# The second scatter's row tags: written by GpSimd ahead of its transfers, or by ScalarE among its gelus

## The chip, the cores and the metric

The program runs on one core of one Trainium2 chip. The metric is the device time of one execution in microseconds (us). The core has TensorE (PE, with its weight loads PEld), VectorE (DVE), ScalarE (ACT), GpSimd (POOL), and SyncE (SP), which only starts transfers. GpSimd also starts transfers, and writes their descriptors itself.

## What is computed

64 images of 3 x 196 x 196 become 14 x 14 patch tokens and one class token, and 32 text tokens are added, so 229 tokens of 128 numbers an image:

```
h = concat([cls; patches @ W + b] + pos, emb2[hash2] + emb3[hash3] + emb4[hash4])
h = h + gau(layernorm(h))          # gated attention unit inside an image
t = layernorm(h)                   # all 64 x 229 tokens
shared = sum over 2 experts: gelu(t @ sw1.T + sb1) @ sw2.T + sb2
cw     = softmax(t @ gate_w.T + gate_b), kept at its two largest of 8 entries
routed = sum over the two chosen experts e: cw[e] * (gelu(t @ rw1[e].T + rb1[e]) @ rw2[e].T + rb2[e])
out = h + shared + routed
```

## The kernel before, in words

Every engine has its own in-order program; the order is written out by hand and engines meet at semaphores. Images are taken in pairs, 32 of them (PAIRS). A pair has four chunks of at most 117 rows (CHUNKS), so a buffer of a pair is 128 partitions x 4 chunks x 130 numbers (ROW): 128 values, then two numbers of tag, the row's number in the table of results and its weight.

1. Embedding and attention, pair by pair. For each pair the normed rows t go to DRAM (x2r_dram as rows, x2t_dram as columns), and GpSimd scatters each row a first time, to the slot of its first expert in slots_dram: four indirect transfers a pair (`scatter_rows` of the first program, L429 to L439).
2. The shared experts of the first 18 pairs (EARLY_PAIRS), in step with the second scatter. Pairs 0 and 1 are run while stage 1 ends. For each pair TensorE does eight up products (L1155 to L1157), ScalarE eight gelus (`gelu`, L1163) and one copy of the result (`copy_out`, L1207), VectorE four casts to 16 bits (L1172), four subtracts for the low half (L1174, both inputs in SBUF) and one accumulation (L1223), TensorE the down products (L1196 to L1198). VectorE also works out the tables of the routed tiles between its pairs.
3. Beside it the second scatter. The weight of a row's second expert is known only when all rows have their logits, so the rows are read back: SP's `load_rows(i)` (L1355) loads pair i's rows into one of four buffers (rows_s, ROWS_BUFS), once the buffer's scatter of four pairs ago has landed. ScalarE's `tag_rows(i)` (L1487 to L1490) waits for the load and writes the 2 tag numbers of all 4 chunks, 128 x 8 numbers copied from tag_2nd, between two gelus: two a pair, behind the third and the seventh gelu, the first one ahead of pair 2. GpSimd's `scatter_rows(i)` (L1428 to L1436) waits for `tagged` and starts four indirect transfers. Before its first group GpSimd has finished the first scatter and four small set-up operations.
4. Routed experts: 122 tiles of 256 slots. SP waits until all 32 groups are scattered (L1403) before it loads the first tile (L1376); TensorE transposes it (L1734) and multiplies, and GpSimd scatters the results to y_dram (L1444).
5. The shared experts of the other 14 pairs, beside the sums of the two routed results of each row, and the output.

Line L401 to L406, in stage 1, is the text gather: GpSimd copies three hash columns into a small buffer, waits for that copy's own semaphore, and starts an indirect gather.

Of the kernel before, what the change touches and what calls it, by code (L numbers as in the profile page):

```python
# [27 lines left out]
ACT = mybir.ActivationFunctionType  # L28
# [10 lines left out]
PAIRS = IMGS // 2  # L39
# [5 lines left out]
HID = 128  # L45
# [1181 lines left out]
def experts_and_combine(nc, keep, done, bank, acc, w_hi, w_lo, b1, ident, top8, slot_2nd, tag_2nd, region_at, next_at, ones, b2, shared_col,  # L1227
                        x_cols, row_bufs, x2t_dram, x2r_dram, slots_dram, y_dram, out):
    LAG, AHEAD = 2, 2
    ROWS_BUFS, TILE_BUFS, Y_BUFS, Y_TILES = 4, 8, 5, 8  # L1230
    assert TILES <= NCH
    with ExitStack() as ctx:
# [3 lines left out]
        def sem(name):  # L1236
            return keep.enter_context(nc.semaphore(name))
# [25 lines left out]
        rows_s = row_bufs  # L1263
# [15 lines left out]
        centred, exps, tags_up, tables_up = sem("centred"), sem("exps"), sem("tags_up"), sem("tables_up")  # L1279
        scratch_up, scaled, filled = sem("scratch_up"), sem("scaled"), sem("filled")  # L1280
        rows_in = [sem(f"rows_in{n}") for n in range(ROWS_BUFS)]
        scattered = [sem(f"scattered{n}") for n in range(ROWS_BUFS)]
        tagged = sem("tagged")
# [26 lines left out]
        def reaches(t, n):  # L1310

            return not (isinstance(t, int) and t < n)
# [27 lines left out]
        def of_expert(table, at, unit, n, chosen):  # L1340

            return table[:, at:at + (EXPERTS - 1) * unit + n][:, bass.ds(chosen, n)]

        def tiles(eng, step):

            for t in range(TILES):
                step(t, t % 8, t // 4)
# [73 lines left out]
        def gpsimd(pool):  # L1421
            pool.memset(fill[:, :, :], 0.0).then_inc(filled, 1)
            pool.wait_ge(filled, 1)
            pool.memset(fill[:, :, HID:HID + 1], UNUSED).then_inc(filled, 1)
            pool.iota(tile_no[:, :], pattern=[[1, TILES]], base=0, channel_multiplier=0,
                      allow_small_or_imprecise_dtypes=True).then_inc(set_up, 1)
            pool.memset(zeros[:, :], 0.0).then_inc(set_up, 1)
            def scatter_rows(i):  # L1428
                b = i % ROWS_BUFS
                pool.wait_ge(tagged, i + 1)  # L1430
                for c in range(4):
                    m = CHUNKS[c % 2][1]
                    pool.indirect_dma_start(  # L1433
                        out=slots_dram, in_=rows_s[0:m, b, c, :], in_offset=None,
                        out_offset=bass.IndirectOffsetOnAxis(ap=slot_2nd[0:m, 4 * i + c:4 * i + c + 1], axis=0)
                    ).then_inc(scattered[b], 16)  # L1436

            def scatter_y(t):
                s = t % Y_TILES
                pool.wait_ge(row_set, t + 1)  # L1440
                pool.wait_ge(y_ready, t + 1)
                for c in range(TILE_CH):

                    pool.indirect_dma_start(  # L1444
                        out=y_dram, in_=y_sb[:, s, c, :], in_offset=None,
                        out_offset=bass.IndirectOffsetOnAxis(ap=y_row[:, s, c:c + 1], axis=0),
                        bounds_check=2 * TOKENS - 1, oob_is_err=False).then_inc(y_out[s], 16)

            def sum_y(i):
                b = i % Y_BUFS  # L1450
                pool.wait_ge(y_in[b], 32 * (i // Y_BUFS + 1))
                for c, (at, n) in enumerate(CHUNKS):
                    pool.dma_start(y[0:n, b, :, c, 0:HID], y_v[i, at:at + n, :, HID:], accum_op=ALU.add).then_inc(summed[b], 16)  # L1453

            for i in range(PAIRS):
                scatter_rows(i)
            pool.wait_ge(tables_up, 3)
            pool.memset(scratch[:, :], 0.0).then_inc(scratch_up, 1)
            for t in range(TILES):
                scatter_y(t)  # L1460
            for i in range(PAIRS):
                sum_y(i)
# [18 lines left out]
        def scalar(act):  # L1481
            act.wait_ge(centred, 1)
            act.activation(expd, expd, ACT.Exp).then_inc(exps, 1)
            for parity in range(2):
                act.wait_ge(done.t_out[parity], 16 * PAIRS // 2)

            def tag_rows(i, b):  # L1487

                act.wait_ge(rows_in[b], 4 * (i - b) + 16)
                act.activation(rows_s[:, b, :, HID:], tag_2nd[:, bass.ds(4 * i, 4), :], ACT.Copy).then_inc(tagged, 1)  # L1490

            def pair(i):

                half = {2: (None, 1)}.get(i, (2 * i - 4, 2 * i - 3))
                for f in range(NG):
                    early.gelu(act, i, f)
                    n = half[f // 4] if f % 4 == 2 else None
                    if n is not None and n < PAIRS:
                        tag_rows(n, n % ROWS_BUFS)
                early.copy_out(act, i - 1)  # L1500
                if i + 2 < EARLY_PAIRS:
                    early.load(act, i + 2, i % 2)

            act.wait_ge(tags_up, 1)
            tag_rows(0, 0)
            for i in range(2, EARLY_PAIRS):
                pair(i)

            def columns(t, s8):
                act.wait_ge(x_tr, t + 1)  # L1510
                if reaches(t, 4):
                    act.wait_ge(up_done, 2 * (t - 3))
                act.activation(xT[:, s8 % 4, 0, :], tr_bank[s8 % 2][:, 0:TILE], ACT.Copy).then_inc(x_hi, 1)

            def out_y(t, s8):

                act.wait_ge(down_done, t + 1)
                if reaches(t, Y_TILES):
                    act.wait_ge(y_out[s8], 2 * TILE_CH * (t - s8))
                for c in range(TILE_CH):  # L1520
                    last = act.activation(y_sb[:, s8, c, :], down_bank[s8 % 2][:, c * HID:(c + 1) * HID], ACT.Copy,  # L1521
                                          scale=rows[:, s8, c, HID + 1:HID + 2])
                last.then_inc(y_ready, 1)

            def gelu(t, s8, e, half):
                act.wait_ge(up_done, 2 * t + half + 1)
                if reaches(t, 2):
                    act.wait_ge(hid_ready, t - 1)
                for f in (2 * half, 2 * half + 1):
                    act.activation(gel[:, s8 % 2, f, :], up_bank[s8 % 2][half][:, (f % 2) * TILE:(f % 2 + 1) * TILE],  # L1530
                                   ACT.Gelu, bias=of_expert(b1, SHARED * NF + f, NF, 1, e)).then_inc(gel_ready, 1)

            def step(t, s8, four):
                if s8 % 4 == 0:
                    experts.load(four)
                e = experts.of(s8 % 4, NF)
                gelu(t, s8, e, 0)
                gelu(t, s8, e, 1)
                if not (isinstance(t, int) and t + AHEAD >= TILES):
                    columns(t + AHEAD, (s8 + AHEAD) % 8)  # L1540
                if reaches(t, LAG):
                    out_y(t - LAG, (s8 - LAG) % 8)

            experts = Experts(act)
            act.wait_ge(tables_up, 3)
            for t in range(AHEAD):
                columns(t, t)
            early.copy_out(act, EARLY_PAIRS - 1)
            act.wait_ge(early.hid_ready, NJ * EARLY_PAIRS)
            tiles(act, step)  # L1550

            out_y(TILES - 2, (TILES - 2) % 8)
            act.wait_ge(hid_ready, TILES)

            def scale_y(i):

                act.wait_ge(summed[i % Y_BUFS], 32 * (i // Y_BUFS + 1))
                for c in range(4):
                    part = y[:, i % Y_BUFS, c // 2, c % 2, 0:HID]
                    last = act.activation(part, part, ACT.Copy, scale=weight_1st[:, 4 * i + c:4 * i + c + 1])  # L1560
                last.then_inc(scaled, 1)

            for k in range(LATE_PAIRS):
                for f in range(NG):
                    late.gelu(act, k, f)
                    if k == 0 and f == 3:
                        out_y(TILES - 1, (TILES - 1) % 8)
                    if f % 4 == 3:
                        due = combined(k)
                        for i in due[:len(due) // 2] if f == 3 else due[len(due) // 2:]:  # L1570
                            scale_y(i)
                if k > 0:
                    late.copy_out(act, k - 1)
                if k + 2 < LATE_PAIRS:
                    late.load(act, k + 2, k % 2)
            for i in range(PAIRS - 2, PAIRS):
                scale_y(i)
            for img in range(2):
                late.copy_out(act, LATE_PAIRS - 1, img)
# [312 lines left out]
```

## Time and profile before

| what | us |
|---|---|
| median of 3 runs (1309.06 to 1318.32) | 1314.39 |
| the profiled execution, its own time | 1308.16 |
| its span from first to last instruction | 1306.4 |
| PE busy | 1206.5 (92%) |
| DVE busy | 987.9 (76%) |
| POOL busy | 861.9 (66%) |
| ACT busy | 823.0 (63%) |

Some 2 us of the profiled execution lie around its span. Busy shares are means over stages with different limits. "issue" is time in which an engine waited for nothing that the profile shows; an arrow names what ended an idle time.

### The profile page before, as it was taken

Reading aid. Unit: us, or ns where it says so; the run is one execution under the profiler, and the core shown is the slowest. Engines: PE = TensorE matmul, PEld = TensorE weight load, DVE = VectorE, ACT = ScalarE, POOL = GpSimd, SP = SyncE. Lnnn points to the kernel's source line nnn. Section 1 sums busy time; section 2 is a strip of 40 time slices with the busy share of each in tenths; the row PEclk is TensorE's granted clock in tenths of the full one; section 3 lists DMA queues with packets and bytes.
Section 4 is the critical chain, followed back from the end, with each engine's and each line's share of the span. In section 5 each row is a group of like instructions: output and inputs, shape, how many; then the busy total and the mean of one; then the engine's idle time right before and its main releaser. Section 6 shows DMA issues by size and latency. Waiting matters only on the chain.

```text
span 1306.4 us, 32973 instructions
## 1 busy us (share of the span) xinstructions
PE 1206.5 (92%) x9758; PEld 911.9 (70%) x9758; DVE 987.9 (76%) x2605; ACT 823.0 (63%) x1966; POOL 861.9 (66%) x820
## 2 busy tenths in 40 slices
PE   5999999999999998799879569999999999989998
PEld 2778777777777776444445258989889898845445
DVE  5788888888888887688667447777777777759887
ACT  2565566656565665464445247778777777757786
POOL 5336766666667654587778746677678888774554
PEclk9999999999999999899989889999999999999999
DMA  6333343343334312233443223333333333248997
GB/s 172 99 106 115 119 123 120 120 133 125 122 130 133 123 60 82 75 107 110 119 132 107 70 78 85 86 88 87 83 84 86 84 86 87 70 89 172 186 190 153
DMA packets 137276, 143.57 MB, mean 110 GB/s; under 512 B 21628, under 2 KB 116473, under 8 KB 137108
## 3 DMA queue, kind: packets, MB, share of 16 engines
q1 hardware_dynamic: 96084, 93.91, 24.8%
q0 software_dynamic: 36992, 40.97, 13.7%
q10 hardware_dynamic: 4032, 6.57, 1.9%
q8 instruction: 90, 1.47, 0.5%
q14 instruction: 78, 0.64, 0.2%
HBM read 86.37 MB, written 55.96 MB: 109 GB/s over the span
## 4 chain that ended last, share of the span: by engine, by line
PE 38%; POOL 32%; issue 22%; DMA 3%; DVE 2%; ACT 1%; SPq 0%; POOLq 0%; ACTq 0%; DVEq 0%
POOL slots_dram L1433 10%; POOL slots_dram L436 8%; PE bank L1767 4%; PE bank L1744 4%; PE bank L1768 4%; PE bank L1769 4%; PE bank L1746 4%; PE bank L1745 4%; POOL rstd L467 3%; DMA scratch<-y_dram 3%; POOL rstd L473 2%; PE bank L1734 2%; POOL emb L406 2%; POOL w_lo L426 2%; PE bank L1196 1%
## 5 line engine op out<-in xcount | busy, mean ns | idle before, releaser
L1444 POOL DMA_INDIRECT y_dram<-y_sb,y_row x244 | 287.6, 1179 | 112.4 <-issue 69.5
L1530 ACT ACTIVATE gel_all<-bank,b 128x256 f32<-128x256 f32 x488 | 192.8, 470 | 46.2 <-PE bank L1746 45.6
L1163 ACT ACTIVATE gel_all<-bank,b 128x458 f32<-128x458 f32 x256 | 154.0, 639 | 75.4 <-PE bank L1157 50.7
L1433 POOL DMA_INDIRECT slots_dram<-row_bufs,slot_2nd x128 | 149.1, 1165 | 38.9 <-issue 38.6
L1767 PE MATMUL bank<-w_hi,hid_all 128*128 x976 | 172.5, 220 | 0.4
L1768 PE MATMUL bank<-w_lo,hid_all 128*128 x976 | 169.7, 219 | 0.0
L1769 PE MATMUL bank<-w_hi,hid_all 128*128 x976 | 169.7, 219 | 0.0
L1657 DVE CAST hid_all<-gel_all 128x1024 f16<-128x1024 f32 x122 | 85.0, 697 | 99.5 <-ACT gel_all L1530 99.5
L436 POOL DMA_INDIRECT slots_dram<-row_bufs,slot_1st x128 | 132.8, 1038 | 38.6 <-issue 38.3
L1659 DVE TENSOR_TENSOR hid_all<-gel_all,hid_all 128x1024 f16<-128x1024 f32 x122 | 149.5, 1225 | 4.2
L1174 DVE TENSOR_TENSOR hid_all<-gel_all,hid_all 128x916 f16<-128x916 f32 x128 | 142.4, 1113 | 4.4
L1744 PE MATMUL bank<-xT_r,w_hi 128*128 128x256 f16 x488 | 133.4, 273 | 8.8 <-issue 6.5
L1172 DVE CAST hid_all<-gel_all 128x916 f16<-128x916 f32 x128 | 85.0, 664 | 68.8 <-ACT gel_all L1163 68.5
L1745 PE MATMUL bank<-xT_r,w_hi 128*128 128x256 f16 x488 | 133.1, 273 | 0.0
L1746 PE MATMUL bank<-xT_r,w_lo 128*128 128x256 f16 x488 | 133.1, 273 | 0.0
L918 PE MATMUL bank<-xin,tokw 126*128 126x392 f32 (+1 forms) x320 | 115.3, 509 | 9.9 <-DMA tokw<-in_tokw_rest 9.9
L1453 POOL DMA_DIRECT2D scratch<-y_dram x64 | 79.3, 2120 | 57.9 <-DMA scratch<-y_dram 57.4
L1026 PE MATMUL bank<-kern,v_sb 117*128 117x229 f32 (+1 forms) x512 | 111.8, 361 | 0.8 <-ACT v_sb L827 0.8
L1026 PEld LDWEIGHTS bank<-kern,v_sb 117*128 117x128 f32 (+1 forms) x512 | 94.6, 190 | 23.6 <-issue 12.7
L1767 PEld LDWEIGHTS bank<-w_hi,hid_all 128*128 128x128 f16 x976 | 95.3, 98 | 10.0 <-issue 7.6
L1155 PE MATMUL bank<-x_cols,w_hi 128*128 128x458 f16 x256 | 92.6, 362 | 10.0 <-ACT gel_all L1163 10.0
L1521 ACT ACTIVATE y_sb<-bank,rows_r 128x128 f32<-128x128 f32 x244 | 76.2, 363 | 38.3 <-PE bank L1769 37.8
(183 smaller groups left out, 3109.9 us busy)
## 6 DMA issues: line engine op xcount, KB each, us to landing
xin<-in_xmain SPq DMA_DIRECT2D x32, 771.8 KB
rows_r<-slots_dram SPq DMA_DIRECT2D x122, 130.0 KB
x2r_dram<-row_bufs SPq DMA_DIRECT2D x32, 260.0 KB, 2.7
row_bufs<-x2r_dram SPq DMA_DIRECT2D x32, 260.0 KB, 2.8
x2t_dram<-x2T SPq DMA_DIRECT2D x32, 229.0 KB, 3.0
x_cols<-x2t_dram ACTq DMA_DIRECT2D x28, 229.0 KB, 3.0
wstage<-in_ffn_w SPq DMA_DIRECT2D x32, 160.0 KB, 2.3
xin<-in_xrest SPq DMA_DIRECT2D x32, 128.6 KB
```

The lines of the kernel that those rows point to most:

```text
L436: pool.indirect_dma_start(out=slots_dram, in_=rows_1st[0:m, buf, c, :], in_offset=None, out_offset=bass.IndirectOffsetOnAxis(ap=slot_1st[0 ...
L1026: last = pe.matmul(av_bank[img][:, e * SEQ:(e + 1) * SEQ], v_sb[0:rows, img, c, e * P:(e + 1) * P], kern[0:rows, img, c, :], start=c == 0, ...
L1163: act.activation(self.gel[:, f // 2 % 2, f % 2, :], self.up_dst(k, f), ACT.Gelu, bias=self.b1[:, f:f + 1]).then_inc(self.gel_ready, 1)
L1433: pool.indirect_dma_start(out=slots_dram, in_=rows_s[0:m, b, c, :], in_offset=None, out_offset=bass.IndirectOffsetOnAxis(ap=slot_2nd[0:m, ...
L1444: pool.indirect_dma_start(out=y_dram, in_=y_sb[:, s, c, :], in_offset=None, out_offset=bass.IndirectOffsetOnAxis(ap=y_row[:, s, c:c + 1], ...
L1530: act.activation(gel[:, s8 % 2, f, :], up_bank[s8 % 2][half][:, (f % 2) * TILE:(f % 2 + 1) * TILE], ACT.Gelu, bias=of_expert(b1, SHARED * ...
L1744: pe.matmul(dst, hi, xT[:, s8 % 4, 0, :], start=True, stop=False)
L1745: pe.matmul(dst, hi, xT[:, s8 % 4, 1, :], start=False, stop=False)
L1746: last = pe.matmul(dst, lo, xT[:, s8 % 4, 0, :], start=False, stop=True)
L1767: pe.matmul(part, h_hi, w2_hi, start=False, stop=False)
L1768: pe.matmul(part, h_hi, w2_lo, start=False, stop=False)
L1769: last = pe.matmul(part, h_lo, w2_hi, start=False, stop=f == NF - 1 and c == TILE_CH - 1)
```

## The change

GpSimd itself waits for the loaded rows, copies the tags of a group and raises `tagged`, and then waits for `tagged` as before. It waits once for the weights (tags_up) ahead of the first group. ScalarE's `tag_rows`, its calls and its wait for tags_up are gone. The transfers are the same.

```diff
             def scatter_rows(i):
                 b = i % ROWS_BUFS
+                pool.wait_ge(rows_in[b], 16 * (i // ROWS_BUFS + 1))
+                pool.tensor_copy(rows_s[:, b, :, HID:], tag_2nd[:, 4 * i:4 * i + 4, :]).then_inc(tagged, 1)
                 pool.wait_ge(tagged, i + 1)
...
+            pool.wait_ge(tags_up, 1)
             for i in range(PAIRS):
                 scatter_rows(i)
...
-            def tag_rows(i, b):
-
-                act.wait_ge(rows_in[b], 4 * (i - b) + 16)
-                act.activation(rows_s[:, b, :, HID:], tag_2nd[:, bass.ds(4 * i, 4), :], ACT.Copy).then_inc(tagged, 1)
-
             def pair(i):

-                half = {2: (None, 1)}.get(i, (2 * i - 4, 2 * i - 3))
+
                 for f in range(NG):
                     early.gelu(act, i, f)
-                    n = half[f // 4] if f % 4 == 2 else None
-                    if n is not None and n < PAIRS:
-                        tag_rows(n, n % ROWS_BUFS)
...
-            act.wait_ge(tags_up, 1)
-            tag_rows(0, 0)
```

## Rows read from the trace of the kernel before

**Rows 1.** The page's chain of work that ended last, by line.

```profile
POOL slots_dram L1433 10%; POOL slots_dram L436 8%; PE bank L1767 4%; PE bank L1744 4%; PE bank L1768 4%; PE bank L1769 4%; PE bank L1746 4%; PE bank L1745 4%; POOL rstd L467 3%; DMA scratch<-y_dram 3%; POOL rstd L473 2%; PE bank L1734 2%; POOL emb L406 2%; POOL w_lo L426 2%; PE bank L1196 1%
```

**Rows 2.** The page's groups: busy us, mean ns, then idle before, with releaser.

```profile
L1433 POOL DMA_INDIRECT slots_dram<-row_bufs,slot_2nd x128 | 149.1, 1165 | 38.9 <-issue 38.6
```

**Rows 3.** L1433 (min/median/max ns, first and last start), and TensorE's timeline (start, length).

```profile
L1433 POOL DMA_INDIRECT slots_dram<-row_bufs,slot_2nd x128: 937/991/2046, 567.0 to 753.9; - x128
...
759.14 0.69 PE L1734 MATMUL bank<-ident,rows_r 128*128 128x128 f32 x2 [18.56 <-DMA rows_r<-slots_dram]
```

**Rows 4.** Windows: stretch, busy of PE, PEld, DVE, ACT, POOL, then PEclk, DMA.

```profile
758.00:762.00 4.00, 2.36 (x8) 1.21 (x9) 0.85 (x2) 0.77 (x2) 1.18 (x1) 0.50 0.52 126
```

**Rows 5.** ScalarE's tag line, and what its idle time before it waited for.

```profile
L1490 ACT ACTIVATE row_bufs<-tag_2nd x32: 198/209/211, 560.1 to 737.4; 128x8 f32<-128x8 f32 x32
...
  DMA row_bufs<-x2r_dram: 43.7, 16
```

**Rows 6.** ScalarE's timeline, the copies that close pairs 2 and 4 (pairs 3 and 5 running).

```profile
577.08 0.64 ACT L1207 ACTIVATE y_cols<-bank,shared_col 128x458 f32<-128x458 f32 x1
...
597.03 0.63 ACT L1207 ACTIVATE y_cols<-bank,shared_col 128x458 f32<-128x458 f32 x1
```

**Rows 7.** GpSimd's timeline, copies ahead of transfers, and L406's waits (us, times).

```profile
317.66 0.20 POOL L401 COPY hash_now<-hashes 128x3 uint32<-128x3 uint32 x1
318.68 1.01 POOL L406 DMA_INDIRECT emb<-in_emb,hash_now  x1 [0.82 <-POOL hash_now L401]
...
327.64 0.20 POOL L461 COPY top<-mx 128x32 f32<-128x32 f32 x1
328.05 1.08 POOL L436 DMA_INDIRECT slots_dram<-row_bufs,slot_1st  x1 [0.21 <-issue]
...
  POOL hash_now L401: 13.1, 16
```

**Rows 8.** Timelines of VectorE and GpSimd where two copies met two-input operations.

```profile
18.23 0.88 DVE L752 SCALAR_TENSOR_TENSOR uvw<-kern,gs,uvw 128x640 f16<-128x640 f32 x1 [1.11 <-ACT uvw L782]
...
18.37 0.79 POOL L401 COPY hash_now<-hashes 128x3 uint32<-128x3 uint32 x1
...
538.26 1.11 DVE L1174 TENSOR_TENSOR hid_all<-gel_all,hid_all 128x916 f16<-128x916 f32 x1
...
539.12 0.33 POOL L461 COPY top<-mx 128x32 f32<-128x32 f32 x1
```

**Rows 9.** Groups in 567 to 600 (three), 680 to 720 (two), 740 to 755 (one).

```profile
L1174 DVE TENSOR_TENSOR hid_all<-gel_all,hid_all 128x916 f16<-128x916 f32 x14 | 15.6, 1112 | 0.5
L1172 DVE CAST hid_all<-gel_all 128x916 f16<-128x916 f32 x14 | 9.1, 653 | 0.0
L1433 POOL DMA_INDIRECT slots_dram<-row_bufs,slot_2nd x22 | 27.4, 1247 | 6.6 <-issue 6.3 <-ACT row_bufs L1490 0.3
...
L1172 DVE CAST hid_all<-gel_all 128x916 f16<-128x916 f32 x15 | 10.1, 673 | 9.2 <-ACT gel_all L1163 9.2
L1433 POOL DMA_INDIRECT slots_dram<-row_bufs,slot_2nd x27 | 32.6, 1209 | 8.2 <-issue 8.2
...
L1433 POOL DMA_INDIRECT slots_dram<-row_bufs,slot_2nd x12 | 11.5, 960 | 3.7 <-issue 3.7
```

**Rows 10.** Timelines: a group's last transfer and the subtract, first and last of 17.

```profile
577.39 1.53 POOL L1433 DMA_INDIRECT slots_dram<-row_bufs,slot_2nd  x1 [0.30 <-issue]
...
578.70 1.11 DVE L1174 TENSOR_TENSOR hid_all<-gel_all,hid_all 128x916 f16<-128x916 f32 x1
...
738.30 1.33 POOL L1433 DMA_INDIRECT slots_dram<-row_bufs,slot_2nd  x1 [0.30 <-issue]
...
738.85 1.11 DVE L1174 TENSOR_TENSOR hid_all<-gel_all,hid_all 128x916 f16<-128x916 f32 x1
```

**Rows 11.** The list of transfers: KB each where known, median us from issue to landing.

```profile
row_bufs<-x2r_dram SPq DMA_DIRECT2D x32, 260.0 KB, 2.8
...
slots_dram<-row_bufs,slot_2nd POOLq DMA_INDIRECT x128, 2.8
```

## The prediction

> **What bounds the kernel now.** I read the chain of work that ended last first. By line, GpSimd's second scatter (L1433) is the largest named piece, 10.2% of the span, and much of the "issue" share beside it is the gap ahead of each of its transfers [rows 1]. So the stage to read is the one in which GpSimd sends each row a second time, to the slot of its second expert. The group view of L1433 gives it: 128 transfers of 1.165 us mean and 38.6 us of gaps that wait for nothing, 0.30 us each [rows 2]. The view of that line gives its edges: the first transfer starts at 567.0, the last at 753.9 and ends 0.9 later, at 754.8: 187.8 us for 32 groups of four, 5.87 us a group. On TensorE's timeline the next work is the transpose of the first routed tile at 759.14, after 18.56 us of idling that a load of rows ended [rows 3], so its last work on the pairs was over at 740.6; that load waits until all four buffers are scattered. GpSimd's queue alone sets when the routed experts begin. TensorE resumes at half its clock (0.50 in 758 to 762) [rows 4], so a longer gap costs no more of that restart.
>
> ScalarE now writes the tags. Its 32 copies take 0.209 us each and are never late for GpSimd; it idles 43.7 us ahead of 16 of them until rows have landed, and the last is written at 737.4, long before the last group is sent [rows 5]. All of that is on an engine that is done before GpSimd is.
>
> **What is removed.** ScalarE loses 32 x 0.209 = 6.7 us of copies and the 43.7 us of waits inside its gelu queue. The shared-expert pairs then run at the pace that they keep where no wait lay between: the copies that close two pairs start at 577.08 and 597.03, so 9.98 us a pair [rows 6]. Twelve pairs remain from there (18 are run in this stage): 597.03 + 12 x 9.98 = 716.8, where now the last tag alone is at 737.4 [rows 5]. That is 21 us earlier for ScalarE, TensorE and VectorE, and worth nothing by itself: the next work of all three waits for GpSimd.
>
> **What is added, first term: the round trip.** Each of 32 groups gets a wait for its rows, a copy of 128x8 and a wait for that copy, all in GpSimd's own order; behind them stand the four transfers of the group, and behind the last group the routed tiles. The trace has this very form in the text gather: a transfer ends at 317.66, a copy of 0.20 starts at once, and the next transfer, which waits for the copy's semaphore, starts 0.82 later, at 318.68; over 16 such waits it is 13.1 us, 0.82 each [rows 7]. Against the plain gap of 0.30 the group pays 0.20 + 0.82 - 0.30 = 0.72 us. The other end is a copy that nothing on GpSimd waits for: 0.20 long, the following transfer after 0.21 [rows 7], so 0.20 + 0.21 - 0.30 = 0.11. The change waits for its own copy, so I take 0.72: 32 x 0.72 = 23.0 us, with 3.5 us as the low end.
>
> **Second term: the copy meets VectorE.** Of the earlier small copies two met a VectorE operation with two inputs in SBUF. One started at 18.37 inside an operation that ended at 19.11, and ended at 19.16, 0.79 instead of 0.20; the other started at 539.12 inside the shared experts' subtract, which ended at 539.37, and ended at 539.45, 0.33 instead of 0.20 [rows 8]. Both look held until the operation was over. In the scatter stage the same subtract runs 14 times in 33 us, 1.112 each, 47% of the time [rows 9]; at random that is 0.47 x 0.56 = 0.26 us a group. Going through the 32 present starts of a group, 17 fall into a subtract or one of the two table operations of that kind, with 11.8 us left of them in all, 0.37 a group; the first such is at 578.92 with 0.89 left, the last at 739.63 with 0.33 [rows 10]. They are above random because a transfer held up by the cast ends just as the subtract begins. I take 0.40, between 0.26 and the 0.45 that the denser VectorE would make of it. It holds while VectorE is busy, 567 to 717, at 5.87 + 0.72 + 0.40 = 7.0 us a group 21 groups: 8.4 us. Bounds: nothing, if the two rows are chance, and 21 x 1.03 = 22 us, if every copy meets a whole subtract.
>
> The Trainium skill, SBUF — State Buffer, section Who interferes with whom, has it as a rule: a VectorE instruction with both inputs in SBUF contends with a GpSimd instruction that reads SBUF, and the second to come is blocked until the first is over. By that rule each copy waits as above and the sum is the one I give; without it the sum is the first rival's, and the two copies above bear it out so far.
>
> **Third term: what VectorE costs the transfers.** The transfers take 0.960 us where VectorE is idle (740 to 755), 1.247 with 14 casts in 33 us and 1.209 with 15 in 40 [rows 9]: (1.247 - 0.960) x 22 / 14 and (1.209 - 0.960) x 27 / 15 are both 0.45 us a cast. The price is per cast, not per time, so pairs that are finished 21 us earlier give GpSimd nothing by that: the same casts fall into the same transfers, 149.1 - 128 x 0.960 = 26 us in all. Only casts that fall into the new gaps cost nothing: 0.72 of 7.0 us is 10%, 2.6 us, a little more because a cast follows the subtract that held the copy. I take -3 (0 to -6).
>
> Waits that could be added and are hidden: rows of group i + 4 are loaded when group i has landed, 2.8 us after its last transfer, and take 2.8 us [rows 11]; three groups of at least 4 x 1.26 = 5 us lie between, so GpSimd finds them there with some 10 us to spare. If that cover went, it would idle by the difference in each group. The one wait for the second weights is over by 560.1, where the first tag is now written [rows 5], and GpSimd comes to it at 567 [rows 3]. The transfers, their sizes and SP's loads stay as they are, and the loads only move with the groups. ScalarE loses the wait ahead of its first tag too, on an engine off the path.
>
> **The sum.** 23.0 + 8.4 - 3 = +28.4 us on the chain: the scatter ends near 783, and everything after it moves by that, as its order doesn't change. On the profiled execution, 1308.16, it makes 1336.6. That execution is the fastest but one of four; three runs gave 1309.06, 1314.39 and 1318.32 (median 1314.39), and the mean of the four is 1312.5. I put the sum on this: 1341.
>
> **Rivals.**
> First: copies aren't held by VectorE. Then 23.0 - 3 = +20, 1332.5. For it: only two rows show the hold. Against: both end within 0.1 us of the operation that they met. Chance 0.19.
> Second, on the other side: the round trip is hidden. If GpSimd's front end takes in the next transfer while the copy runs, as it does behind copies that nobody there waits for [rows 7], a group pays 0.11 to 0.24 and the total is 4 to 8 us, less 3 for casts: +3, 1315.5, not to be told from no change. It decides as soon as the own wait costs under 0.4 us a group. Against: 16 text gathers of the same form pay 0.82. Chance 0.10.
> Third: the copies lock into step with VectorE and each meets a whole subtract: 23 + 22 - 3 = +42, 1354.5. For it: many starts of a group have 0.88 to 1.03 left [rows 10]. Rows that come too late would look like it in the total. Chance 0.06.
> Fourth: the kernel gets faster because ScalarE's 43.7 us were what bounded. That needs the routed experts to start with ScalarE's last pair; but TensorE idles 18.56 us after it, until GpSimd's rows are in [rows 3]. What it could give at most is GpSimd without casts for the 21 us: some 15 transfers x 0.25 = 4 us. No row prices a gain over 1%; 0.03 is kept for what rows can't show.
> The forecast itself keeps 0.62.
>
> **How the numbers follow.** 1% is 13 us, about what a measurement of this kernel can tell from no change. The forecast, the first and the third rival are beyond it: 0.62 + 0.19 + 0.06 = 0.87 slower; the second is within, 0.10; faster 0.03. The range reaches from the first rival at the lowest of the runs, 1309 + 20 = 1329, less some 6 us for a cheaper round trip, 1323, to the third rival's 1354.5 and a few us of spread, 1357. Below it lie the second and fourth rivals, 0.13, above it some 0.05.
>
> **What would show it.** In the profile of the changed kernel the second scatter should start at 567 as now (its first transfer 0.7 later) and end near 783, with 32 gaps near 0.8 us ahead of the first transfer of a group, put down to GpSimd's own copy, and the rest still at 0.30. The 32 copies should be near 0.20 us where VectorE is idle and up to 1.3 us where they meet a subtract, some 0.5 in the mean before 717. ScalarE's last gelu of the pairs should be near 717, with no idling on loaded rows, and TensorE idle some 70 us ahead of the first transpose, near 787. After it all stretches should be as long as before. I am wrong if the gap ahead of a group stays at 0.30, if GpSimd is seen idling on loaded rows, or if the stretch behind the first routed tile gets shorter or longer.

## The result and the profile after

The changed kernel takes 1324.33 us in the median of 10 runs (1322.01 to 1328.62), the kernel before 1315.49 in the median of 10 (1309.06 to 1318.79): a ratio of 1.0071, 95% interval 1.0052 to 1.0089. It is slower, by 9 us (0.7%) and not by the 28 that were forecast; the time lies at the low edge of the range (1323). The profiled execution took 1326.08, with a span of 1324.3, and its second scatter ended at 770.84, not near 783.

The page of the changed kernel, its groups (busy us, mean ns, idle before), and below them the view of the new line on GpSimd (min/median/max ns):

```profile
L1435 POOL DMA_INDIRECT slots_dram<-row_bufs,slot_2nd x128 | 148.6, 1161 | 39.9 <-issue 30.5
```

```profile
L1431 POOL COPY row_bufs<-tag_2nd x32: 181/386/1077, 569.2 to 765.6; 128x8 f32<-128x8 f32 x32
...
  POOL slots_dram L1435: 10.5, 32
```

The 128 transfers take what they took [rows 2]. Their gaps are 39.9 us against 38.9; the 1.0 more lies in two gaps, 1.07 at 625.96 and 0.47 at 751.55, ahead of the 33rd and the 114th transfer, and every run below in which GpSimd writes the tags has a long gap at these same two transfers. Their cause is open. The last line is the wait of the transfers for the 32 copies: 10.5 us, 0.33 each, where the prediction had 0.82. The copies themselves are of very different lengths. GpSimd's timeline at some of them, early and late in the stage, with the VectorE operations that they met:

```profile
587.08 1.25 POOL L1435 DMA_INDIRECT slots_dram<-row_bufs,slot_2nd  x1 [0.30 <-issue]
588.26 1.11 DVE L1174 TENSOR_TENSOR hid_all<-gel_all,hid_all 128x916 f16<-128x916 f32 x1
588.34 1.08 POOL L1431 COPY row_bufs<-tag_2nd 128x8 f32<-128x8 f32 x1
589.72 1.06 POOL L1435 DMA_INDIRECT slots_dram<-row_bufs,slot_2nd  x1 [0.30 <-POOL row_bufs L1431]
...
595.23 1.11 DVE L1174 TENSOR_TENSOR hid_all<-gel_all,hid_all 128x916 f16<-128x916 f32 x1
596.00 0.39 POOL L1431 COPY row_bufs<-tag_2nd 128x8 f32<-128x8 f32 x1
...
609.24 0.74 DVE L1172 CAST hid_all<-gel_all 128x916 f16<-128x916 f32 x1
609.54 0.47 POOL L1431 COPY row_bufs<-tag_2nd 128x8 f32<-128x8 f32 x1
...
760.30 0.20 POOL L1431 COPY row_bufs<-tag_2nd 128x8 f32<-128x8 f32 x1
760.80 0.99 POOL L1435 DMA_INDIRECT slots_dram<-row_bufs,slot_2nd  x1 [0.30 <-POOL row_bufs L1431]
```

The gap behind a copy is the plain 0.30. A copy alone is 0.20 (from 723 on, with VectorE idle, all nine are). Before that most are longer and look held: the one at 596.00 ends at 596.39, 0.05 after the subtract that ran (595.23 + 1.11), and the one at 588.34 ends at 589.42, 0.05 after another; the one at 609.54 ends at 610.01, 0.03 after the cast (609.24 + 0.74).

On TensorE's timeline the first routed tile now comes after a longer idle, and ScalarE's last copy ahead of that idle is at 715.86 (738.04 in the kernel before), as it no longer waits for rows:

```profile
715.86 0.64 ACT L1207 ACTIVATE y_cols<-bank,shared_col 128x458 f32<-128x458 f32 x1 [0.52 <-PE bank L1198]
...
775.23 0.69 PE L1727 MATMUL bank<-ident,rows_r 128*128 128x128 f32 x2 [56.65 <-DMA rows_r<-slots_dram]
```

18.56 us of idling [rows 3] became 56.65. From the first copy, 569.24, to the end of the last transfer, 770.84, the stage is 201.6 us. Before, it was 187.8 from its first transfer [rows 3] and 188.0 from the end of GpSimd's set-up, 0.2 earlier:

```profile
566.96 1.41 POOL L1433 DMA_INDIRECT slots_dram<-row_bufs,slot_2nd  x1 [0.20 <-issue]
```

### The profile page after: what moved, and what is told of

Same layout as the page of the kernel before. It is cut to its first block, busy times and chain, and to the rows that moved or that the text cites. A ratio compares the mean times of both kernels' runs of the same rounds, so it can differ in the third digit from the quotient of the medians.

```text
span 1324.3 us, 32973 instructions
## 1 busy us (share of the span) xinstructions
PE 1207.7 (91%) x9758; PEld 914.9 (69%) x9758; DVE 989.1 (75%) x2605; ACT 821.5 (62%) x1934; POOL 876.2 (66%) x852
## 3 DMA queue, kind: packets, MB, share of 16 engines
q0 software_dynamic: 36992, 40.97, 13.6%
## 4 chain that ended last, share of the span: by engine, by line
PE 38%; POOL 34%; issue 22%; DMA 2%; ACT 1%; DVE 1%; SPq 0%; POOLq 0%; ACTq 0%; DVEq 0%
POOL slots_dram L1435 11%; POOL slots_dram L436 9%; PE bank L1760 4%; PE bank L1737 4%; PE bank L1761 4%; PE bank L1762 4%; PE bank L1739 4%; PE bank L1738 4%; POOL rstd L467 3%; POOL rstd L473 2%; PE bank L1727 2%; POOL emb L406 2%; POOL w_lo L426 2%; DMA scratch<-y_dram 2%; PE bank L1196 1%
## 5 line engine op out<-in xcount | busy, mean ns | idle before, releaser
L1435 POOL DMA_INDIRECT slots_dram<-row_bufs,slot_2nd x128 | 148.6, 1161 | 39.9 <-issue 30.5
L1727 PE MATMUL bank<-ident,rows_r 128*128 128x128 f32 x244 | 47.5, 277 | 57.1 <-DMA rows_r<-slots_dram 57.1
```

The lines of the kernel that those rows point to most:

```text
L1435: pool.indirect_dma_start(out=slots_dram, in_=rows_s[0:m, b, c, :], in_offset=None, out_offset=bass.IndirectOffsetOnAxis(ap=slot_2nd[0:m, ...
```

## The experiments

There are twelve runs. Each ratio is against the kernel before, with its 95% interval. "The stage" is the second scatter.

**The kernel before again, twice, and the changed kernel again** (no edit), for what differs from run to run.

> The kernel before, unchanged, for a second profile: its first profiled execution (1308.16) lies 7 us under the median of its ten runs (1315.49), the changed kernel's (1326.08) 2 us over its own. First theory: the length of the second scatter varies, because how transfers and casts fall on each other differs from run to run; then the stage from the first to the end of the last transfer is 190 to 195 us here and not 187.8. Second theory: the stage is 187.8 within 1 us again and the runs differ elsewhere, in the first 50 us or behind the first routed tile.

> The kernel before once more, for a third profile. First theory: what differs between its executions is the start (566.7 and 567.4 so far) and the stretch behind the scatter (551.6 and 554.4), and the second scatter stays within 187 to 191 us. Second theory: the scatter itself reaches 193 us or more in some executions, and the two seen so far were short ones.

> The changed kernel once more, for a second profile. First theory: the second scatter is 199 to 203 us again, 11 to 13 more than in the three profiles of the kernel before (187.8, 189.4, 190.1), and the stretch behind it 551 to 555 as there. Second theory: the first profile was a long one; the scatter is below 198 us, which would be nearer to the 9 to 10 us between the medians.

They took 1313.22, 1314.71 and 1326.88 us. Views of the transfers' line in the three (first and last start):

```profile
L1433 POOL DMA_INDIRECT slots_dram<-row_bufs,slot_2nd x128: 938/1003/2042, 567.7 to 756.2; - x128
```

```profile
L1433 POOL DMA_INDIRECT slots_dram<-row_bufs,slot_2nd x128: 937/1100/2040, 568.9 to 758.1; - x128
```

```profile
L1435 POOL DMA_INDIRECT slots_dram<-row_bufs,slot_2nd x128: 937/992/1953, 571.6 to 771.7; - x128
```

With 0.9 for the last transfer the stage of the kernel before is 187.8, 189.4 and 190.1 in its three profiles, so it varies by some 2 us. The first run came out between its two theories (189.4, where one had 187.8 and the other 190 to 195); the second and the third came out as their first theories had it. The changed kernel is the same to 0.1 us from its first to its last transfer (201.0 both times). Counted from the end of GpSimd's set-up, 0.2 us ahead of the first transfer of the kernel before and at the first copy of the changed one, the stage grew by 11 to 14 us, 12 in the mean (201.6 against 188.0, 189.6 and 190.3). Start (567 to 571.6) and the stretch behind the stage (551.6 to 554.4) vary by some us in either kernel.

**The no-operation of the text gather moved.** `settle` issues an instruction that does nothing. The text gather has one behind its own wait; here it stands behind the own wait of each tag copy instead.

```diff
                 pool.wait_ge(hash_set, grp + 1)
-                settle(pool)
...
                 pool.wait_ge(tagged, i + 1)
+                settle(pool)
```

> The changed kernel with the no-operation that stands behind the own wait in the text gather moved behind the own wait of each tag copy. First theory: the 0.82 us of the text gather are the no-operation behind a wait, not the wait. Then the gap ahead of each group's first transfer goes from 0.30 to about 0.8, the second scatter from 201.6 to some 218 us, the total from 1324 to about 1340, and the gap in the text gather falls from 0.82 to 0.30. Second theory: the 0.82 belong to a gather whose list of rows was just copied, and the no-operation is free: gaps stay at 0.30 and 0.82, the total at 1324.

Measured 1339.32, ratio 1.0191 (1.0144 to 1.0238). GpSimd's timeline, the text gather and a late group, and below them the wait of all 16 text gathers (us, times):

```profile
317.58 0.19 POOL L401 COPY hash_now<-hashes 128x3 uint32<-128x3 uint32 x1
318.05 1.01 POOL L405 DMA_INDIRECT emb<-in_emb,hash_now  x1 [0.27 <-POOL hash_now L401]
...
742.75 0.20 POOL L1430 COPY row_bufs<-tag_2nd 128x8 f32<-128x8 f32 x1
743.80 0.99 POOL L1435 DMA_INDIRECT slots_dram<-row_bufs,slot_2nd  x1 [0.86 <-POOL row_bufs L1430]
...
  POOL hash_now L401: 5.4, 16
```

The gap went with the no-operation: 0.27 where it was 0.82, 5.4 us in all where they were 13.1 [rows 7], and 0.86 where it was 0.30. The stage took 218.1 us from its first copy (567.19 to 785.28). The first theory holds.

**Tags without reading SBUF.** The operation writes 4 numbers a partition, not 8; the weights are left out.

```diff
-                pool.tensor_copy(rows_s[:, b, :, HID:], tag_2nd[:, 4 * i:4 * i + 4, :]).then_inc(tagged, 1)
+                pool.iota(rows_s[:, b, :, HID].rearrange("p (i c) -> p i c", i=2), pattern=[[2 * SEQ, 2], [2 * CHUNKS[1][0], 2]],
+                          base=4 * SEQ * i + 1, channel_multiplier=2, ...).then_inc(tagged, 1)
```

> The changed kernel with each tag copy replaced by an operation that writes the row numbers from a counter and reads nothing of SBUF; the weights of the second expert are left out (1.0 stands in their place). First theory: the copies are held because they read SBUF while VectorE's subtract reads two inputs from it. Then the new operations take 0.15 to 0.30 us each, none near 1 us, the second scatter falls from 201.6 by about 6.5 to 195 us, and the total from 1324 to about 1318. Second theory: any operation of GpSimd is held, also one that only writes: still up to 1.1 us, the total stays at 1324.

Measured 1320.34, ratio 1.0046 (1.0027 to 1.0066). The view of the new line:

```profile
L1431 POOL IOTA row_bufs<- x32: 153/175/618, 567.0 to 758.9; 128x4 f32 x32
```

The 32 take 8.5 us, where the copies had 13.0; the stage is 196.6 from its first transfer (201.0 in the changed kernel). None is near 1 us, but the longest is 0.62, where the first theory had 0.30 at most. By the timelines 12 of them ran from start to end inside a subtract and took 0.15 to 0.18, for one that at 586.32, inside a subtract of 586.09 to 587.20. The nine that took 0.46 to 0.62 all ended 0.03 to 0.05 after a cast. So the operation that only writes is not held by the subtract, as the copies were, and is still held by the cast: the first theory holds for the subtract alone.

**ScalarE's waits put back.**

```diff
                     early.gelu(act, i, f)
+                    n = half[f // 4] if f % 4 == 2 else None
+                    if n is not None and n < PAIRS:
+                        act.wait_ge(rows_in[n % ROWS_BUFS], 16 * (n // ROWS_BUFS + 1))
```

> The changed kernel with ScalarE's waits for loaded rows put back between its gelus (without copies). First theory: the shared pairs are off the path and a cast costs GpSimd the same wherever it falls; the pairs end near 740 to 750 again, the second scatter stays at 201 within 2 us and the total at 1324 within 3. Second theory: pairs that are done early do help GpSimd, since it sends the last ten groups undisturbed; then the total rises by 4 us or more.

Measured 1326.95, ratio 1.0087 (1.0058 to 1.0116): 2.6 us above the changed kernel, with intervals that overlap; the profiled execution took 1320.7. Groups in 565 to 790 (GpSimd) and 567 to 760 (ScalarE):

```profile
L1435 POOL DMA_INDIRECT slots_dram<-row_bufs,slot_2nd x128 | 141.7, 1107 | 39.9 <-issue 30.5 <-POOL row_bufs L1431 9.4
L1431 POOL COPY row_bufs<-tag_2nd 128x8 f32<-128x8 f32 x32 | 19.4, 606 | 0.1
...
L1163 ACT ACTIVATE gel_all<-bank,b 128x458 f32<-128x458 f32 x120 | 73.0, 643 | 101.8 <-DMA row_bufs<-x2r_dram 69.1 <-DVE hid_all L1174 17.2 <-PE bank L1157 15.4
```

ScalarE again idles on loaded rows, 69.1 us, the last cast starts at 749.3 instead of 715.4, and GpSimd's transfers and copies sum to 161.1 us against 148.6 + 13.0 = 161.6. The transfers get shorter and the copies longer, and the stage as a whole doesn't change (200.3 from its first transfer, for 201.0). The first theory holds.

**The cast as an operation of two inputs**, in the changed kernel and in the one before (pairs 2 to 17).

```diff
-        dve.tensor_copy(hi, self.gel[:, j % 2]).then_inc(self.hid_hi, 1)
+        dve.tensor_tensor(hi, self.gel[:, j % 2], self.gel[:, j % 2], ALU.max).then_inc(self.hid_hi, 1)
```

> The changed kernel with VectorE's cast of the pairs 2 to 17 made by an operation of two inputs (the larger of the gelu and itself), which takes as long as the subtract. First theory: the cast costs GpSimd 0.45 us each because it takes both of VectorE's ways into SBUF; a two-input operation doesn't hold transfers, only copies. Then the transfers take 0.96 to 1.0 us in the mean (1.16 now), the copies are held more often (0.5 to 0.8 in the mean), the second scatter falls from 201.6 to about 180 us and the total from 1324 to about 1304. Second theory: any busy VectorE operation slows transfers; the new one is longer, so they take 1.2 us or more and the total is 1330 or more.

> The kernel before, with the same two-input operation for the cast of the pairs 2 to 17 (tags still by ScalarE). First theory: transfers of 0.97 us and gaps of 0.30 make the second scatter 163 to 168 us where it is 188 to 189, if ScalarE's tags come in time (two a pair of some 10.3 us); the total goes from 1314 to about 1291. It then beats the changed kernel in either form, as it has no copies on GpSimd. Second theory: transfers stay at 1.17 us or the tags come late, and the total stays at 1314 within 5.

Measured 1340.76, ratio 1.0212 (1.0183 to 1.0242), and 1318.74, ratio 1.0034 (1.0016 to 1.0053). Transfers of the first and the second:

```profile
L1438 POOL DMA_INDIRECT slots_dram<-row_bufs,slot_2nd x128 | 165.3, 1292 | 40.0 <-issue 30.5
```

```profile
L1436 POOL DMA_INDIRECT slots_dram<-row_bufs,slot_2nd x128 | 156.2, 1220 | 38.9 <-issue 38.9
```

The first theory fell in both. Transfers got longer, from 1.16 to 1.29 us and from 1.17 to 1.22, though no cast was left in those pairs: VectorE operations with two inputs in SBUF lengthen these transfers too. The totals are as the second theories had them (1330 or more, and 1314 within 5).

**The subtract or the cast left out**, each filled with zeros in its place.

```diff
-        dve.tensor_tensor(lo, self.gel[:, j % 2], hi, ALU.subtract).then_inc(self.hid_ready, 1)
+        dve.memset(lo, 0.0).then_inc(self.hid_ready, 1)
```

```diff
-        dve.tensor_copy(hi, self.gel[:, j % 2]).then_inc(self.hid_hi, 1)
+        dve.memset(hi, 0.0).then_inc(self.hid_hi, 1)
```

> The changed kernel with the subtract of the pairs 2 to 17 replaced by a fill with zeros (the low half of the gelu is left out there); the cast stays. First theory, as the prediction had it: the cast alone holds the transfers and the subtract alone the copies. Then the transfers stay at 1.16 us, the copies fall from 0.41 to 0.20 to 0.27, the second scatter from 201.6 to 195 to 197 and the total to about 1318. Second theory: the subtract holds transfers as well, since they read their list of slots from SBUF; then the transfers fall to 1.0 to 1.1 us too and the second scatter to 180 to 190.

> The changed kernel with the cast of the pairs 2 to 17 replaced by a fill with zeros (the high half is left out, so the low half takes the whole gelu); the subtract stays. First theory: without casts the transfers take 0.96 to 0.99 us; the copies stay at about 0.4 or get shorter, as transfers no longer end at the start of a subtract. The second scatter falls to 175 to 178 us, the total to about 1299. Second theory: the subtract holds transfers too: they stay above 1.05 us and the second scatter above 185.

Measured 1302.81, ratio 0.9913 (0.9888 to 0.9938), and 1310.94, ratio 0.9981 (0.9966 to 0.9997). Groups on GpSimd in 565 to 790, without the subtract and without the cast:

```profile
L1438 POOL DMA_INDIRECT slots_dram<-row_bufs,slot_2nd x128 | 132.8, 1038 | 39.9 <-issue 30.5 <-POOL row_bufs L1434 9.4
L1434 POOL COPY row_bufs<-tag_2nd 128x8 f32<-128x8 f32 x32 | 7.6, 237 | 0.1
```

```profile
L1438 POOL DMA_INDIRECT slots_dram<-row_bufs,slot_2nd x128 | 139.8, 1092 | 39.9 <-issue 30.5 <-POOL row_bufs L1434 9.4
L1434 POOL COPY row_bufs<-tag_2nd 128x8 f32<-128x8 f32 x32 | 8.8, 275 | 0.1
```

The second theory holds both times. Over 128 x 0.960 = 122.9 us undisturbed, transfers lose 9.9 us with the cast alone, 16.9 with the subtract alone, and 25.7 with both (148.6): the two nearly add up, and the subtract is the larger. The fills of 0.44 us that stand in for either cost the transfers nothing that shows: by the timelines the 12 transfers of the first run that met nothing but a fill took 0.96 us in the mean, like the 37 that met no VectorE operation. In the second run the 13 that met nothing but a subtract took 1.34.

**One copy for two groups.**

```diff
+                if i % 2 == 0:
+                    for n in range(2):
+                        pool.wait_ge(rows_in[b + n], 16 * (i // ROWS_BUFS + 1))
+                    pool.tensor_copy(rows_s[:, b:b + 2, :, HID:], tag_2nd[:, 4 * i:4 * i + 8, :]...).then_inc(tagged, 1)
+                    pool.wait_ge(tagged, i // 2 + 1)
```

> The changed kernel with one tag copy for two groups (128x16, 16 copies instead of 32). First theory: the copies are the whole price of the change (13.0 us of copies, 0.41 each, and nothing for their waits), so half of them cost half: some 6.5 us, the second scatter 195, the total 1324 - 6 = 1318. Second theory: waiting for two loads at once makes GpSimd wait for rows, or each copy is held twice as long; the total stays at 1324 or rises.

Measured 1317.33, ratio 1.0024 (1.0009 to 1.0038), 7 us under the changed kernel. Groups in 565 to 790:

```profile
L1437 POOL DMA_INDIRECT slots_dram<-row_bufs,slot_2nd x128 | 146.3, 1143 | 39.9 <-issue 34.7 <-POOL row_bufs L1433 4.5 <-DMA row_bufs<-x2r_dram 0.6
L1433 POOL COPY row_bufs<-tag_2nd 128x16 f32<-128x16 f32 x16 | 8.0, 498 | 0.0
```

The copies fell by 5.0 us and the transfers by 2.3, and GpSimd waited for rows only 0.6 us in all. The first theory holds.

**22 pairs beside the scatter.**

```diff
-EARLY_PAIRS = 18
+EARLY_PAIRS = 22
```

> The changed kernel with 22 instead of 18 pairs of the shared experts beside the second scatter and 10 instead of 14 at the end. First theory: the gain that the change set free is TensorE's idle time ahead of the first routed tile (some 54 us where it was 18); four pairs of 10 us fit in there, the scatter is longer by four pairs of casts, 16 x 0.45 = 7 us, and the last stage gets shorter by up to 40 us less that it is held by its transfers: total 1324 + 7 - 15 to 30, so 1301 to 1316. Second theory: the last stage is set by the sums' transfers alone and doesn't get shorter: 1329 or more.

Measured 1326.56, ratio 1.0088 (1.0057 to 1.0119). TensorE's idle ahead of the first routed tile, and a window of the last stage (busy of PE, PEld, DVE, ACT, POOL, clock, DMA share):

```profile
780.55 0.69 PE L1727 MATMUL bank<-ident,rows_r 128*128 128x128 f32 x2 [24.97 <-DMA rows_r<-slots_dram]
...
1205.00:1235.00 30.00, 22.23 (x109) 11.26 (x108) 20.55 (x27) 18.74 (x47) 20.48 (x18) 0.89 0.98 189
```

The four pairs fit in: 24.97 us of idling instead of 56.65, and the stage is 5.7 us longer (206.7 from its first transfer, for 201.0). But the end of the kernel, from the start of the last scatter of results on (1178.8 here), got only 2 to 3 us shorter: 145.9 for 149.0 and 148.0 in the changed kernel's two profiles. In the window shown TensorE was busy 22.23 of 30 us where the changed kernel has 29.47, at a granted clock of 0.89 where it has 1.00, and the DMA share is as full as there (0.98, 0.95). That fits an end that is held by its transfers; no run here isolates it. Neither theory holds in full: the end does get shorter, by less than the scatter loses.

## Why the prediction was right in direction and wrong in size

The path was right: GpSimd's queue sets when the routed experts begin, and what it was given to do came out as a later start of them. The gap ahead of a group stayed at 0.30, the first of the signs of being wrong that the prediction names.

The text gather's 0.82 us was taken for the price of a wait for one's own copy. That is the step that failed: **the first term, the round trip**. The gather has a no-operation behind that wait (`settle`, L404), the new code has none; both ends of the term were priced, and the wrong one chosen for "this very form". Moving the no-operation moved the gap. Without holds a group pays the copy's 0.20 and no more, as the plain gap of 0.30 stood there before: 32 x 0.20 = 6.4 us, where the prediction had 23.0. The second rival had the size of this term, 0.11 to 0.24 a group, and its condition, an own wait under 0.4 us. Its total of +3 left out the copies held by VectorE, and its cause, that GpSimd takes in the next transfer while the copy runs, is not shown by any run. That the time lies in the range at all is luck: its low edge allowed 6 us for a cheaper round trip, and the round trip was 16.6 us cheaper.

The second term, copies held by VectorE, came out as 13.0 - 6.4 = 6.6 us against 8.4 forecast, with 20 of the 22 copies of 569 to 711 ending 0.03 to 0.06 us after an operation of VectorE. Nine of those ended behind a subtract, with 3.1 us over their 0.20 each, and 11 behind a cast, with 3.5 us. The prediction had counted the cast among the transfers' losses only, so the nearness of the sum is in part luck. With half the copies the price fell by 7 us, and without the reading by 4.

The third term was -3 and measured -0.5 (148.6 against 149.1 of transfers [rows 2]); from the kernel before's other two profiles it is -2 and -3 (150.6 and 151.4). So the forecast lies within what differs between profiles. Its reasoning was partly wrong: 0.45 us a cast is 0.45 for a cast and its subtract, and the subtract has the larger part. It didn't show in the forecast, since each cast has one subtract.

What hid or didn't: the shared pairs end at 716 as forecast (716.8), and are worth nothing that shows, by the run with the waits put back. GpSimd never idles on rows in the changed kernel. TensorE restarts behind its idling at half clock again (0.50, the 1.2 GHz level), and its granted clock dips once more, by the windows of the changed kernel (busy of PE, PEld, DVE, ACT, POOL, then clock and DMA):

```profile
774.00:778.00 4.00, 2.28 (x7) 1.16 (x8) 0.85 (x2) 0.77 (x2) 1.22 (x1) 0.50 0.53 127
...
786.00:790.00 4.00, 3.06 (x15) 2.32 (x16) 3.42 (x8) 1.05 (x3) 0.00 (x0) 0.61 0.00 0
```

The dip isn't the change's: the second profile of the kernel before has one too (0.57 in 774 to 778), and ahead of both TensorE was busy 1.8 of 4 us (784 to 788 here, 770 to 774 there). Nothing of this shows in the time: the stretch behind the stage is 553.5 and 552.5 against 551.6 to 554.4 before.

Summed anew, 6.4 + 6.6 + 1.0 of gaps - 0.5 of transfers = 13.5 us on the first profile of before (201.6 - 188.0 = 13.6), and the profiles give 12.3 on the mean of its three; the medians differ by 9, or by 10 against later runs of the kernel before (1314.1 to 1314.5). Those 2 to 3 us are open: the profiles of the changed kernel lie 2 to 3 us above its median, those of before 1 to 7 below 1315.49, and start and end vary by as much. (The prediction put its sum on a profiled execution that it calls the fastest but one of four; 1308.16 is the fastest.)

The Trainium skill (SBUF — State Buffer, Who interferes with whom) names the rule that the second of two to come is blocked until the first is over: the copies' ends agree, 596.39 against 596.34 of the subtract. The same section says that an operation with two inputs in SBUF contends with a GpSimd instruction that reads SBUF, "not with one that only writes it". For the operation that only writes the trace agrees: 0.15 to 0.18 us inside a subtract, 12 times. The indirect transfers got longer as well, by 16.9 us in all with the subtract alone; they take a list of slots from SBUF, which would make them readers by that rule, but no run here separates this from another cause.

## What to carry to other kernels

An engine that sets the end pays for every small operation moved to it, however idle the engine was that gave it up: find first whose queue the next stage waits for. When a price is taken from another place in a trace, list every instruction between the two rows, no-operations too, before calling it the same form. A small operation on GpSimd beside a busy VectorE cost its own 0.20 us here and 0.30 more in holds (6.6 us over 22 copies), and half as many copies of twice the size took 8.0 us in place of 13.0.

## What the runs showed of the hardware that was not expected

A no-operation behind an own wait costs GpSimd some 0.5 us (gaps of 0.30 and 0.86, of 0.27 and 0.82; 13.1 and 5.4 us over 16 text gathers), while the one at L432, behind waits for other engines, doesn't show (0.21 between a copy and the first scatter's transfer [rows 7]). GpSimd's wait for its own last copy costs nothing beyond the plain 0.30 gap. Beside VectorE's operations GpSimd's indirect transfers get longer, by 0.28 us a subtract with two inputs in SBUF (16.9 us over the 61 in the stage of the run without casts) and by 0.17 a cast (9.9 us over the 60 in that without subtracts).
